# Attention and a quantised feed-forward layer on 8 cores: other loads at the start, and the rows of the maxima placed by TensorE and ScalarE

**Trace summary.** How to read it: one execution, slowest core, us unless ns; L and a number is a source line. 1 busy time by engine, 2 the same in 40 slices (tenths; PEclk the granted TensorE clock), 3 DMA queues, 4 the chain that set the end, 5 groups by cost and what they waited for, 6 DMA issues and landing times.

```text
span 144.8 us, 1967 instructions; the slowest of 8 cores (140.9 to 144.8 us)
## 1 busy us (share of the span) xinstructions
PE 112.9 (78%) x623; PEld 43.5 (30%) x623; DVE 96.3 (67%) x186; ACT 88.2 (61%) x129; POOL 64.7 (45%) x135
## 2 busy tenths in 40 slices
PE   6509999017999577997999999979948927788891
PEld 2114573001223122331333244433313302244450
DVE  5506443209799777999699936495399695769912
ACT  3000439905628793779979997943695979738130
POOL 8960261602222165677656274490294501697000
PEclk9985799965599999999999999999995995699999
DMA  4999899698099998896000000039200000000011
GB/s 61 146 163 217 267 231 208 161 319 310 5 288 155 148 153 125 248 309 256 5 1 1 1 5 1 5 90 371 125 2 0 0 0 0 0 0 5 0 72 72
DMA packets 8509, 16.39 MB, mean 113 GB/s; under 512 B 1284, under 2 KB 4756, under 8 KB 7732
## 3 DMA queue, kind: packets, MB, share of 16 engines
q1 hardware_dynamic: 7972, 15.49, 42.5%
q0 software_dynamic: 240, 0.66, 2.1%
q10 hardware_dynamic: 288, 0.13, 1.3%
HBM read 12.46 MB, written 0.52 MB: 90 GB/s over the span
## 4 chain that ended last, share of the span: by engine, by line
PE 28%; DMA 21%; DVE 14%; issue 12%; POOL 9%; SPq 9%; ACT 6%; POOLq 0%; DVEq 0%
DMA k_rows<-probs 8%; PE sm L321 7%; DMA q_rows<-max_row 7%; DMA probs<-wk 6%; DVE negmax L625 5%; PE st L306 5%; PE pv L350 4%; PE st L334 4%; SPq L224 3%; SPq L219 3%; PE misc L539 2%; DVE probs L773 2%; PE st L513 2%; POOL spare L1028 2%; PE st L409 2%
## 5 line engine op out<-in xcount | busy, mean ns | idle before, releaser
L625 DVE TENSOR_REDUCE negmax<-sm 128x1 f32<-128x512 f32 x64 | 41.8, 684 | 12.3 <-PE sm L321 11.3
L868 ACT ACTIVATE probs<-st 128x1024 f32<-128x1024 f32 x32 | 32.4, 1023 | 12.0 <-PE st L334 9.4
L321 PE MATMUL sm<-k_rows,q_rows 128*128 128x512 bf16 x64 | 26.6, 424 | 9.0 <-DMA k_rows<-probs 6.6
L334 PE MATMUL st<-q_rows,k_rows 128*128 128x512 bf16 x64 | 19.1, 380 | 3.8 <-DMA q_rows<-max_row 3.8
L859 ACT ACTIVATE spare<-raw 128x1024 bf16<-128x1024 f32 x16 | 16.8, 1050 | 7.7 <-DMA raw<-w 7.7
L409 PE MATMUL sm<-zeros 128*128 128x512 bf16 x37 | 13.9, 531 | 4.9 <-ACT probs L931 3.7
L1013 POOL CAST max_parts<-negmax 128x4 bf16<-128x4 f32 x16 | 4.0, 250 | 28.5 <-DVE negmax L625 28.5
L1028 POOL TENSOR_SCALAR raw<-raw,wstat 128x512 int16<-128x512 f32 x24 | 16.5, 704 | 0.0
L350 PE MATMUL pv<-probs,vone 128*32 128x256 f32 x192 | 14.7, 389 | 0.0
L321 PEld LDWEIGHTS sm<-k_rows,q_rows 128*128 128x128 bf16 x64 | 6.3, 100 | 27.6 <-DVE negmax L625 17.0
L306 PE MATMUL st<-xs,probs 128*128 128x512 f32 x16 | 10.2, 797 | 4.9 <-DMA probs<-wk 4.9
(11 more groups left out here) (150 smaller groups left out, 194.6 us busy)
## 6 DMA issues: line engine op xcount, KB each, us to landing
raw<-w SPq DMA_DIRECT2D x8, 1024.0 KB, 7.3
k_rows<-probs SPq DMA_DIRECT2D x11, 128.0 KB, 5.2
q_rows<-probs SPq DMA_DIRECT2D x8, 128.0 KB, 5.0
q_rows<-ln_g SPq DMA_DIRECT2D x1, 1024.0 KB, 6.8
k_rows<-ln_b SPq DMA_DIRECT2D x1, 1024.0 KB, 8.6
xs<-x SPq DMA_DIRECT2D x1, 512.0 KB, 6.1
q_rows<-probs POOLq DMA_DIRECT2D x4, 128.0 KB, 7.4
out<-raw SPq DMA_DIRECT2D x2, 256.0 KB, 2.0
```

What stands on the lines that cost most here:

```text
L321: pe.matmul(sm[:, i % 2], q_rows[:, o, hl, P * i:P * (i + 1)], k_rows[:, o, hl], start=True, stop=True).then_inc(sm_ready, 1)
L334: mm = pe.matmul(st[:, i], k_rows[:, o, hl, P * i:P * (i + 1)], q_rows[:, o, hl], start=True, stop=True)
L625: dve.tensor_reduce(negmax[:, head % 2, i:i + 1], sm[:, i % 2], AX, ALU.max, negate=True).then_inc(sm_read, 1)
L868: act.activation(probs[:, head % (2 * GH), 2 * half:2 * half + 2], st[:, 2 * half:2 * half + 2], ACT.Exp).then_inc(exp_done, 1)
```

**Old kernel.**

| what | value |
|---|---|
| time, median of 3 | 147.09 us (146.18 to 147.28) |
| time of the profiled execution | 146.58 us |
| its span on the slowest core | 144.8 us (cores: 140.9 to 144.8) |
| TensorE busy | 112.9 us (78%) |
| VectorE busy | 96.3 us (67%) |
| ScalarE busy | 88.2 us (61%) |
| GpSimd busy | 64.7 us (45%) |
| loads and stores | 16.39 MB |
| first maximum product, first and last exponential start | 31.85, 42.47 and 92.27 us |

**Computes.**

```python
# per batch element: x [256, 512], mask [512]; 16 heads of 16
Q, K, V = proj(Wq), proj(Wk), proj(Wv)               # W @ x, turned, split into heads
att = Q K^T / sqrt(16) + b[0]
att = att * m + (1.0 - m) * NEG_INF
y = softmax(att) V                                   # [256, 512], fp32
# FFN over rows of y: 512 -> 2048 -> 512
h = silu(bitlinear158(y, w1, b1))                    # rms norm, 8-bit activations, ternary weights
h = gelu(h)
h = layer_norm(h, ln_g, ln_b)
return x + bitlinear158(h, w2, b2)
# ternary weights: w * 1/mean(|w|), rounded, clipped to -1..1
```

**Change tried.**

- The mask enters as one row of 2 KB, and a product with a column of ones spreads it over 128 partitions in PSUM; VectorE copies it to `mb`. Before, a DMA broadcast it.
- Wk and Wq are packed on the host by unit, so that one load brings both for a unit. x, these and Wv are laid out so that each partition reads one contiguous piece; x is loaded once more in its old layout, for the residual sum.
- The second piece of w1 is loaded behind the rows of unit 0, no longer ahead of them. SyncE no longer moves rows of the maxima; unit 1's rows, then the vectors, then w2 follow without waits between.
- The copies of the parts lie interleaved (row 6d + k instead of 16k + d), and the rows of the maxima stand right behind them, at 96 to 98.
- GpSimd writes the parts of the maxima into columns 96 to 98 of `pad`, whose other columns are zero. Four products with the identity put them into partitions 96 to 98 of a whole PSUM bank, and a ScalarE copy (3 x 512) writes them into `q_rows`, between the two exponentials of a slot. Before, there was one transpose, a VectorE copy and a DMA of 3 KB.
- Four absolute sums of w1 move into slots 0 to 3, those of w2 to slots 4 to 11; the scaling of w1 starts two slots later.

```diff
-MEAN_SLOT = 1
+MEAN_SLOT = 3
-W1_CLIP_SLOT = {3 + n: n for n in range(8)}
-W2_SLOT = {1: 0, 2: 1, 6: 2, 7: 3, 8: 4, 9: 5, 10: 6, 11: 7}
+W1_CLIP_SLOT = {5 + n: n for n in range(8)}
+W1_SLOT = {0: 4, 1: 5, 2: 6, 3: 7}
+W2_SLOT = {4: 0, 5: 1, 6: 2, 7: 3, 8: 4, 9: 5, 10: 6, 11: 7}
...
-                    eng.dma_start(k_rows[DH * k:DH * (k + 1), o], k_parts[:, o, i]).then_inc(loaded[o], 16)
+                    eng.dma_start(k_rows[k:R_MAX:NPROD, o], k_parts[:, o, i]).then_inc(loaded[o], 16)
...
-                sp.dma_start(xs[:], x[0].rearrange("(k p) t -> p k t", p=P)).then_inc(x_loaded, 16)
-                sp.dma_start(wqkv[:, 1], wk.rearrange("(k p) c -> p k c", p=P)).then_inc(wk_loaded, 16)
-                sp.dma_start(wqkv[:, 0], wq.rearrange("(k p) c -> p k c", p=P)).then_inc(wq_loaded, 16)
-                sp.dma_start(mb[:], mask[0].partition_broadcast(P)).then_inc(mask_loaded, 16)
-                sp.dma_start(wqkv[:, 2], wv.rearrange("(k p) c -> p k c", p=P)).then_inc(wv_loaded, 16)
+                sp.dma_start(xs[:], x[0].rearrange("(p k) t -> p k t", k=CT)).then_inc(x_loaded, 16)
+                for o in range(UB):
+                    sp.dma_start(wqk_sb[:, o], wqk[o].rearrange("(p k) c -> p k c", k=CT)).then_inc(wqk_loaded[o], 16)
+                sp.dma_start(wv_sb, wv.rearrange("(p k) c -> p k c", k=CT)).then_inc(wv_loaded, 16)
...
                 load_weight(0, 0)
-                load_weight(0, 1)
                 sp.wait_ge(rows_ready, 1)
                 sp.wait_ge(aux_ready, 1)
...
                 sp.wait_ge(q_left_loaded, 16 * POOL_LOADS)
+                load_weight(0, 1)
                 load_weight(0, 2)
                 load_weight(0, 3)
-                move_row(0)
-                load_weight(1, 0)
-                move_row(1)
-                load_k(1, 0)
-                load_q(1, 0, Q_ROWS[0][0:1])
-                move_row(2)
...
+                for i in range(3):
+                    load_k(1, i)
+                    load_q(1, i)
...
-                for head in range(5, H):
-                    move_row(head)
-                    if head < 4 + WCH:
-                        load_weight(1, head - 4)
+                for c in range(WCH):
+                    load_weight(1, c)
+                sp.wait_ge(v_ready, 2)
+                sp.dma_start(xs[:], x[0].rearrange("(k p) t -> p k t", p=P)).then_inc(x_again, 16)
...
-                        pe.wait_ge(mrow_loaded[head % 2], 16 * (head // 2 + 1))
+                        pe.wait_ge(mrow_evac, head + 1)
...
-                    pe.transpose(mrow, max_parts[:, head % 2].rearrange("p a b -> p (a b)"), ident_b[:]).then_inc(mrow_ready, 1)
+                    for i in range(TT):
+                        mm = pe.matmul(misc[0:R_BIAS, P * i:P * (i + 1)], pad[:, head % 2, i, 0:R_BIAS], ident_b[:],
+                                       start=(i == 0), stop=(i == TT - 1))
+                    mm.then_inc(mrow_ready, 1)
...
+                pe.wait_ge(ones_ready, 1)
+                pe.wait_ge(mask_loaded, 16)
+                pe.matmul(misc[:], ones[0:1], m_row[:], start=True, stop=True).then_inc(mask_spread, 1)
                 pe.wait_ge(x_loaded, 16)
...
+                dve.wait_ge(mask_spread, 1)
+                dve.tensor_copy(mb[:], misc[:]).then_inc(mb_ready, 1)
...
-                def row_evac(head):
-                    dve.wait_ge(mrow_ready, head + 1)
-                    ge(dve, mrow_loaded[head % 2], 16 * (head // 2))
-                    dve.tensor_copy(max_row[:, head % 2], mrow).then_inc(mrow_evac, 1)
...
+                def place_row(head):
+                    act.wait_ge(mrow_ready, head + 1)
+                    act.activation(q_rows[R_MAX:R_BIAS, head // HU, head % HU], misc[R_MAX:R_BIAS], ACT.Copy).then_inc(mrow_evac, 1)
...
                 split_qk(1)
-                for n in range(2, 2 * WCH):
-                    abs_sum(0, n)
+                place_row(0)
+                abs_sum(0, 2)
+                place_row(1)
+                abs_sum(0, 3)
                 for slot in range(H):
                     exps(slot, 0)
+                    if slot + LAG - 1 < H:
+                        place_row(slot + LAG - 1)
...
                     exps(slot, 1)
                     if slot in SUMS_SLOT:
                         sums_evac(SUMS_SLOT.index(slot))
+                    if slot in W1_SLOT:
+                        abs_sum(0, W1_SLOT[slot])
                     if slot in W2_SLOT:
                         abs_sum(1, W2_SLOT[slot])
...
+                pool.memset(pad[:], 0.0).then_inc(pad_ready, 1)
```

More of the change, by code:

```diff
@@ L45 @@
 K_ROWS = ((2, 3, 4), (1, 5), (0,))
-R_BIAS = DH * NPROD
+R_MAX = DH * NPROD
+R_BIAS = R_MAX + 3
 R_NEG = R_BIAS + 3
-R_MAX = R_NEG + 1
-R_END = R_MAX + 3
+R_END = R_NEG + 1
 QK_ALL = 2 * NPROD
 POOL_LOADS = 5
-MASK_ROWS = R_MAX - R_BIAS
+MASK_ROWS = R_END - R_BIAS
 AUX_T = T * H * MASK_ROWS // P
@@ L71, with build @@
 REWARM = 6
-def build(nc, x, mask, wq, wk, wv, bias, w1, b1, ln_g, ln_b, w2, b2, out):
+def build(nc, x, mask, wqk, wv, bias, w1, b1, ln_g, ln_b, w2, b2, out):
     with ExitStack() as ctx:
@@ L83, in build @@
         xs = sb("xs", [P, CT, T])
+        m_row = sb("m_row", [1, T])
         mb = sb("mb", [P, T])
@@ L92, in build @@
         max_left = sb("max_left", [P, TT])
-        max_parts = sb("max_parts", [P, 2, 3, TT], BF16)
-        max_row = sb("max_row", [3 * TT, 2, P], BF16)
+        pad = sb("pad", [P, 2, TT, R_BIAS + 1], BF16)
         o_sums = sb("o_sums", [P, GROUPS, T])
@@ L121, in carve @@
             return early[:, at[0] - words:at[0]]
-        wqkv = carve(3 * CT * C).rearrange("p (w k c) -> p w k c", w=3, k=CT)
+        wqk_sb = carve(2 * CT * C).rearrange("p (o k c) -> p o k c", o=UB, k=CT)
+        wv_sb = carve(CT * C).rearrange("p (k c) -> p k c", k=CT)
         qf, kf = carve(T), carve(T)
@@ L157, in build @@
         misc = ctx.enter_context(nc.psum_tensor("misc", [P, 512], F32))
-        mrow = misc[0:3 * TT, T // 2:T // 2 + P // 2].bitcast(BF16)
         wmean = [misc[:, 384:384 + 2 * WCH], misc[:, 400:400 + 2 * WCH]]
@@ L165, in build @@
         prod = [pv, misc]
-        x_loaded, wq_loaded, wk_loaded, wv_loaded = sem("x_loaded"), sem("wq_loaded"), sem("wk_loaded"), sem("wv_loaded")
+        x_loaded, x_again, wv_loaded = sem("x_loaded"), sem("x_again"), sem("wv_loaded")
+        wqk_loaded = [sem(f"wqk_loaded{o}") for o in range(UB)]
+        ones_ready, mask_spread, mb_ready = sem("ones_ready"), sem("mask_spread"), sem("mb_ready")
         mask_loaded, aux_loaded = sem("mask_loaded"), sem("aux_loaded")
@@ L182, in build @@
         split_step, max_split, mrow_ready, mrow_evac = sem("split_step"), sem("max_split"), sem("mrow_ready"), sem("mrow_evac")
-        mrow_loaded = [sem(f"mrow_loaded{i}") for i in range(2)]
+        pad_ready = sem("pad_ready")
         st_ready, exp_done, pv_done, o_evac = sem("st_ready"), sem("exp_done"), sem("pv_done"), sem("o_evac")
@@ L223, in load_q @@
                 for k in rows or Q_ROWS[i]:
-                    eng.dma_start(q_rows[DH * k:DH * (k + 1), o], q_parts[:, o, i]).then_inc(loaded[o], 16)
+                    eng.dma_start(q_rows[k:R_MAX:NPROD, o], q_parts[:, o, i]).then_inc(loaded[o], 16)
             return load_k, load_q
@@ L251, in load_weight @@
                                  w[P * n * c:P * n * (c + 1)].rearrange("(k p) f -> p k f", p=P)).then_inc(w_loaded[i][c], 16)
-                def move_row(head):
-                    sp.wait_ge(mrow_evac, head + 1)
-                    sp.dma_start(q_rows[R_MAX:R_END, head // HU, head % HU], max_row[:, head % 2]).then_inc(mrow_loaded[head % 2], 16)
                 load_weight(0, 0)
-                load_weight(0, 1)
                 sp.wait_ge(rows_ready, 1)
                 sp.wait_ge(aux_ready, 1)
-                sp.dma_start(k_rows[R_BIAS:R_MAX], aux_rows).then_inc(aux_moved, 16)
+                sp.dma_start(k_rows[R_BIAS:R_END], aux_rows).then_inc(aux_moved, 16)
                 load_k(0, 0, K_ROWS[0][1:])
@@ L304, in project @@
                 def project(bank, w, o, c):
-                    return pe.matmul(st[:, bank], wqkv[:, w, c, P * o:P * (o + 1)], xs[:, c], start=(c == 0), stop=(c == CT - 1))
+                    return pe.matmul(st[:, bank], wqk_sb[:, o, c, P * (1 - w):P * (2 - w)], xs[:, c], start=(c == 0), stop=(c == CT - 1))
                 def max_scores(head, i):
@@ L320, in max_scores @@
                     o, hl = head // HU, head % HU
-                    pe.matmul(sm[:, i % 2], q_rows[:, o, hl, P * i:P * (i + 1)], k_rows[:, o, hl],
+                    pe.matmul(sm[:, i % 2], q_rows[0:R_END, o, hl, P * i:P * (i + 1)], k_rows[0:R_END, o, hl],
                               start=True, stop=True).then_inc(sm_ready, 1)
@@ L333, in key_scores @@
                     o, hl = head // HU, head % HU
-                    mm = pe.matmul(st[:, i], k_rows[:, o, hl, P * i:P * (i + 1)], q_rows[:, o, hl],
```

(51 more changed lines are left out.)

**After the run.** The changed kernel is slower. By ten runs of each, its median is 154.56 us (150.21 to 155.34) against 147.19 (145.85 to 150.77) of the kernel before. The profiled execution took 151.84 us, with a span of 149.7 us on the slowest core (cores: 145.2 to 149.7).

A forecast was written before the change was run, and what follows sets the result against it. The prediction took load transfers to bound the start and ScalarE the loop. A front gain of 5.6 us less 3.3 given back is 2.3, plus about 1 for longer packets: 147.1 - 3 = 144.1 us, range 140.5 to 147.5.

The forecast's parts named there:

- The first exponential comes 5.6 us earlier: Front, before the first score product: 1 MB less ahead (4.6 us) and an earlier split (about 1 us) save about 5.6 us.
- the further 1 us that was put down for longer packets: Loads: about 1 us less if those with longer packets run faster than bytes alone say.
- A slot with an absolute sum takes ScalarE 3.6 us: Loop: a row copy from PSUM adds about 0.5 us to the 3.09 us that such a slot takes ScalarE.
- Slots 0 to 11 thus take 44.2 us: Loop: ScalarE needs 12 x 3.6 us plus 1.0 for two sums, 44.2 us where it was 40.9.
- the added load, forecast as 3.3: Slots 0 to 11: ScalarE's row copies and additional absolute sums give back 3.3 us of the front gain.
- Behind slot 12 nothing on the path changes: After slot 12: no time gained or lost; the second load of x and later scaling of w1 have room.
- The way to the slower side: Loop: copies wait on GpSimd's split, slots take 3.9 us, ending at 149.5 us; slower by over 1% had chance 0.16.
- TensorE stays just under ScalarE, VectorE has slack: Loop: TensorE needs roughly 3.4 us a slot, just under ScalarE; VectorE loses its small copy and has slack.

**Why the prediction was wrong.**

The prediction was 144.1 us (140.5 to 147.5), with 0.62 for faster and 0.16 for slower; the changed kernel took 2.9% more than the one before, with an interval of 1.9 to 3.8%.

The main cause of the slowdown is a wait in the order of TensorE's instructions. The change moved the last absolute sum of w1 to the end of ScalarE's slot 3 and the product that reads it to the end of TensorE's slot 3. TensorE, which feeds ScalarE, stopped there for 4.04 us, ScalarE then idled 3.54 and 1.06 us, and the granted clock was 0.50 from 49.75 to 55.0 us. With that product alone one slot later, the kernel took 145.53 us, at 0.9934 (0.9888 to 0.9979) of the kernel before instead of 1.0286. The product for w2 makes a second such stop, of 1.5 us, in the last four heads, and where the clock falls behind it that costs more than the stop. The rest of the loss is the load that the change adds to ScalarE, which was foreseen.

Point by point:

- *The first exponential comes 5.6 us earlier, since 1 MB less is ahead of the row loads.* Right: core by core it came 3.2 to 8.5 us earlier, with a median of 5.8. From the slowest core before to the slowest after it is 7.34 us (42.47 to 35.13), which covers the further 1 us that was put down for longer packets; no run takes the 1 MB, the packets and the other new loads apart.
- *A slot with an absolute sum takes ScalarE 3.6 us, of which the copy adds 0.5.* Right: 3.63 us in the trace where it was 3.09; the copy of 3 x 512 takes 0.59 us, as a copy of 128 x 512 does.
- *Slots 0 to 11 thus take 44.2 us.* This is the step that failed. It added up ScalarE's own work and took the other engines to be ready. The stretch took 49.03 us. The sum was right for a kernel without the wait: with the product moved one slot later it took 44.99. So of the 8.2 us by which the stretch grew, 4.1 are the added load, forecast as 3.3, and 4.0 are the stop, forecast as nothing. The diff showed both halves of the wait, the sums moved to slots 0 to 3 and `MEAN_SLOT = 3`, and the prediction read them as load to be added and not as an edge between two queues.
- *Behind slot 12 nothing on the path changes.* Wrong as well: head 12 to the last exponential took 12.80 us instead of 8.94. The product for w2 waits for the row copy of head 14, which now stands between two exponentials; TensorE stops for 1.54 us, and on six of the eight cores its clock falls behind the stop, so that a pair of score products takes 1.01 us instead of 0.60. The two cores that kept a clock of 1.00 took 9.70 and 9.71 us. With this product behind the next key products too, the stretch took 9.36 us at a clock of 1.00, and the kernel 143.82 us, 0.9874 (0.9803 to 0.9945) of before.
- *The way to the slower side: each slot takes 3.9 us, since the copies wait for the split maxima.* It gave a time, 149.5 us, near the measured ones, but by luck, as its mechanism isn't there: slots took 3.6 us, and the loss beyond the forecast was two stops.
- *TensorE stays just under ScalarE, VectorE has slack.* Right while the copies are on ScalarE. With the copies on VectorE and both products moved, slots without a clip of w1 took 3.28 us and those with one 3.58, which VectorE then fills. The twelve slots took 42.70 us instead of 44.57, but the last four heads 11.00 instead of 9.36, behind a late and slow clip on VectorE, and the kernel 143.84 us, the same as with the copies on ScalarE.

With both products moved the measured median of 143.82 lies near the forecast of 144.1, and not by luck: on the slowest core the front then gave 7.5 us where 6.6 were forecast, and the twelve slots took back 3.7 where 3.3 were. The terms for load were good; those for order were missing. Whether placing the rows without a DMA gains anything is not settled: with the transfers of before under the new loads, both products moved and the second load of x early, the one of four runs that can be compared took 141.80 us, and another, profiled, shows full slots of 3.09 us. This speaks for the loads as the gain and the placement as a cost of about 0.5 us a slot, but not more than one run does. The same with the products at their early places and x loaded last took 149.72 us, with GpSimd held until 89.68 us by that load and TensorE at a clock of 0.50 in the first slots.

**What to carry to other kernels.**

Where a diff moves a producer on one engine, find its consumer in the other engine's order and ask what stands behind that consumer: if the waiting engine feeds the producer's engine, a wait drains both, and one slot of distance takes it away. A sum of busy times gives a bound that holds only when there is no such edge. A stop of TensorE is also priced by the clock that it gets afterwards: here a stop of 1.5 us cost some 0.35 us of the last four heads where the clock stayed up, and 1.9 or 3.5 where it fell.

**What the hardware showed.**

- The granted clock fell not only behind a stop of 4.04 us but also around one of 1.5 us, in some cores and not in others of the same execution: from 84 to 94 us it was 1.00 on two cores, 0.83 on four and 0.66 on two, though all eight had the same stop, and from head 12 to the last exponential they took 9.7, 11.3 and 12.8 us. The spans of the eight cores were 145.2 to 149.7 us. Behind a stop of 0.92 us at the same place it stayed at 1.00 on all eight.
- A ScalarE copy of 3 partitions x 512 took 0.59 us, one of 128 x 512 likewise 0.59 to 0.62 us. The Trainium skill (ScalarE: Activation LUTs, What ACT_TABLE_LOAD costs) has the time of such an instruction on 128 partitions as a fixed part and one for each element of a lane; the trace agrees in that the number of partitions made no difference. VectorE took 0.70 us for the copy of 3 x 512.
